# Two gated attention layers in one kernel: query sums, weight splits, last units and first weights in another order

### What does this kernel compute?

```python
def _L1_xattn_ref(hidden_states, cross_attention_states, attention_mask, Wq, Wk, Wv, Wo, q_norm_w, k_norm_w):
    ...
    q = _rmsnorm(q, q_norm_w)
    k = _rmsnorm(jnp.repeat(k, GROUPS, axis=1), k_norm_w)
    scores = jnp.einsum('bhqd,bhkd->bhqk', q, k) * scale
    probs = jax.nn.softmax(scores + attention_mask, axis=-1)
    out = jnp.einsum('bhqk,bhkd->bhqd', probs, v)
    return out.transpose(0, 2, 1, 3).reshape(bsz, q_len, H * HD) @ Wo.T
...
x = x + jnp.tanh(g_xattn[0]) * _L0_xattn_ref(_layernorm(x, axis=-1), ctx_4096, ...)
x = x + jnp.tanh(g_ffn[0]) * _L0_ffn_ref(_layernorm(x, axis=-1), ...)
x = x + jnp.tanh(g_xattn[1]) * _L1_xattn_ref(_layernorm(x, axis=-1), ctx_4096, mask_1x1xSxS2_ff0, ...)
x = x + jnp.tanh(g_ffn[1]) * _L1_ffn_ref(_layernorm(x, axis=-1), ...)
```

### What does the change do?

Four things move in `attend`; nothing is computed otherwise. `turn_sums` stands behind `weigh_values` on TensorE. VectorE splits the next unit's query weights ahead of its wait for `o_hi` and no longer behind it. In the last unit VectorE splits one output tile where it split three, one more ahead of the wait for `o_hi`, and the other two among the last additions; the second half of that unit's output product and its addition move behind the value product. And ScalarE rounds the first three weight tiles of a layer, which GpSimd did.

```diff
@@ gpsimd
             for j in range(LEAD):
-                weights(j)
+                if j >= SPLIT:
+                    weights(j)
@@ scalar
             act.activation(gate[:], gate_in[:], ACT.Tanh).then_inc(gated, 1)
+            for j in range(SPLIT):
+                act.wait_ge(w_load[j % RAW], (j // RAW + 1) * 16)
+                act.activation(w_flat(w_hi, j, j), w_flat(w_raw, j % RAW, j), ACT.Copy).then_inc(w_first_done, 1)
             act.wait_ge(consts, CONSTS)
@@ vector
             def split(j):
-                dve.wait_ge(w_hi_done, j + 1)
+                if j < SPLIT:
+                    dve.wait_ge(w_first_done, j + 1)
+                else:
+                    dve.wait_ge(w_hi_done, j - SPLIT + 1)
...
-                for j in output_tiles(u + 1)[:SPLIT]:
+                for j in output_tiles(u + 1)[:1]:
                     split(j)
                 if u >= HB:
                     accumulate(u - HB, 0)
                 remainder_turn(u, 2)
                 if NCH == 4:
                     remainder_turn(u, 3)
-                if u >= HB:
+                if HB <= u < NU - 1:
                     accumulate(u - HB, 1)
                 maxima(u + 2, 1)
+                for j in output_tiles(u + 1)[1:SPLIT - 1] + query_tiles(u + 1):
+                    split(j)
                 dve.wait_ge(o_hi_done, (u + 1) * O_COPIES)
...
-                for j in query_tiles(u + 1):
-                    split(j)
                 remainder_q(query_of(u))
+            accumulate(NU - 1 - HB, 1)
+            split(place["o", NU - 2])
             for u in range(NU - HB, NU):
                 for half in range(2):
                     accumulate(u, half)
-                for j in output_tiles(NU)[SPLIT:]:
-                    if u == NU - HB:
-                        split(j)
+                if u == NU - HB:
+                    split(place["o", NU - 1])
@@ tensor
-                if u >= HB:
+                if HB <= u < NU - 1:
                     outputs(u - HB, 1)
                 scores(u + 2, 1)
+                weigh_values(u)
+                if u == NU - 1:
+                    outputs(u - HB, 1)
                 if layer == 1 and k == 1 and u + HB < NU:
                     turn_sums(i + 1)
-                weigh_values(u)
                 queries(query_of(u))
```

More of the change, by code:

```diff
@@ L883, in attend @@
         w_load = [sem(f"w_load{slot}") for slot in range(RAW)]
+        w_first_done = sem("w_first_done")
         w_hi_done = sem("w_hi_done")
```

### Where does the old version spend its time?

One profiled execution on the slowest core, in us unless ns is written; L12 is line 12 of the kernel. 1 busy time (PEld: TensorE's weight loads), 2 busy tenths in 40 slices (PEclk: granted clock), 3 DMA queues, 4 the chain that ended last, 5 costly groups with the idle time before them and its releaser, 6 DMA issues. The chain is left out here.

```text
span 2701.8 us, 34845 instructions
## 1 busy us (share of the span) xinstructions
PE 2433.7 (90%) x13088; PEld 2231.2 (83%) x13088; DVE 1449.3 (54%) x2329; ACT 1066.5 (39%) x2434; POOL 954.3 (35%) x802
## 2 busy tenths in 40 slices
PE   8999999979998899999769688999999999998824
PEld 6888888678997698998569478999999999998723
DVE  6222222132302467667443446777777777776697
ACT  3222222132211566667210235555555555554323
POOL 3000000000002455564021075766776676665120
PEclk9999999989998799999889899999999999999657
DMA  6222222162232122222021022333333333322001
GB/s 202 71 71 70 71 70 60 40 211 79 92 94 87 57 77 87 90 83 67 16 71 40 29 86 76 99 103 102 99 96 105 96 104 97 106 83 80 6 0 49
DMA packets 159368, 217.54 MB, mean 81 GB/s; under 512 B 31510, under 2 KB 124082, under 8 KB 158178
## 3 DMA queue, kind: packets, MB, share of 16 engines
q1 hardware_dynamic: 159202, 215.33, 26.0%
HBM read 176.99 MB, written 38.29 MB: 80 GB/s over the span
## 5 line engine op out<-in xcount | busy, mean ns | idle before, releaser
L1062 POOL TENSOR_TENSOR attend_w_hi<-attend_w_raw,attend_one 128x1024 fp32r<-128x1024 f32 (+1 forms) x184 | 339.5, 1845 | 164.3 <-DMA attend_w_raw<-in_wo 84.3
L1234 DVE TENSOR_TENSOR attend_w_lo<-attend_w_raw,attend_w_hi 128x1024 fp32r<-128x1024 f32 (+1 forms) x184 | 255.1, 1388 | 154.2 <-POOL attend_w_hi L1062 153.6
L1371 PE MATMUL attend_ps_gemm<-normed_hi,attend_w_hi 128*128 128x400 f32 x704 | 244.9, 348 | 39.0 <-DVE attend_w_lo L1234 39.0
L1371 PE MATMUL attend_ps_gemm<-attend_o_hi,attend_w_hi 128*128 128x400 f32 x704 | 252.2, 358 | 7.3 <-issue 7.3
L1141 ACT ACTIVATE attend_p<-attend_p,attend_neg_max 100x361 f32<-100x361 f32 x256 | 150.9, 591 | 260.1 <-DVE attend_neg_max L1273 260.1
L1371 PE MATMUL attend_ps_gemm<-attend_o_lo,attend_w_hi 128*128 128x400 f32 x704 | 244.7, 348 | 0.0
L1371 PE MATMUL attend_ps_gemm<-attend_o_hi,attend_w_lo 128*128 128x400 f32 x704 | 244.4, 347 | 0.0
L1371 PE MATMUL attend_ps_gemm<-normed_lo,attend_w_hi 128*128 128x400 f32 x704 | 244.3, 347 | 0.0
L1371 PE MATMUL attend_ps_gemm<-normed_hi,attend_w_lo 128*128 128x400 f32 x704 | 243.2, 345 | 0.0
L301 DVE TENSOR_TENSOR context_k_square<-context_k_rows 128x512 f32<-128x512 f32 (+1 forms) x46 | 31.8, 692 | 346.6 <-ACT context_k_rows L226 346.5
L1150 ACT ACTIVATE attend_p<-attend_p,attend_exp_inv 100x361 f32<-100x361 f32 (+1 forms) x384 | 207.8, 621 | 0.0
(11 more groups left out here) (269 smaller groups left out, 6424.1 us busy)
## 6 DMA issues: line engine op xcount, KB each, us to landing
attend_w_raw<-in_wq SPq DMA_DIRECT2D x88, 512.0 KB, 4.3
attend_w_raw<-in_wo SPq DMA_DIRECT2D x64, 512.0 KB, 4.3
attend_w_raw<-in_wo SPq DMA_DIRECT2D x32, 384.0 KB, 3.6
context_ctx_raw<-in_ctxT SPq DMA_DIRECT2D x8, 1456.0 KB, 7.2
attend_k_raw<-scratch_k SPq DMA_DIRECT2D x64, 180.5 KB, 3.8
context_ctx_raw<-in_ctxF SPq DMA_DIRECT2D x22, 512.0 KB, 4.8
scratch_v<-context_v_out SPq DMA_DIRECT2D x44, 256.0 KB, 2.1
scratch_k<-context_kt_out SPq DMA_DIRECT2D x44, 256.0 KB, 5.1
```

What stands on the lines that cost most here:

```text
L1062: pool.tensor_tensor(hi, w_flat(w_raw, j % RAW, j), one[:hi.shape[0]].to_broadcast(hi.shape), ALU.mult).then_inc(w_hi_done, 1)
L1234: dve.tensor_tensor(w_flat(w_lo, j % SPLIT, j), w_flat(w_raw, j % RAW, j), w_flat(w_hi, j % SPLIT, j).bitcast(F32), ALU.subtract).then_inc ...
L1371: mm = pe.matmul(out, left[a](c), right[b](c), start=(c == 0 and a == b == 0), stop=(c == chunks - 1 and a == 1))
```

### How long did it take before?

| what | value |
|---|---|
| time, median of 3 runs | 2701.08 us |
| profiled execution, own time / span | 2703.54 us / 2701.8 us |
| TensorE (PE) busy, share of span | 2433.7 us, 90% |
| VectorE (DVE) busy | 1449.3 us, 54% |
| ScalarE (ACT) busy | 1066.5 us, 39% |
| GpSimd (POOL) busy | 954.3 us, 35% |
| layer 1, 1900 to 2100 us: PE busy, granted clock | 197.48 of 200 us, 1.00 |
| layer 0, 1260 to 1300 us: PE busy, granted clock | 33.06 of 40 us, 0.93 |
| layer 0, 1300 to 1310 us: PE busy, granted clock | 7.28 of 10 us, 0.59 |
| layer 1, 2460 to 2490 us: PE busy, granted clock | 23.84 of 30 us, 0.93 |

### What did the forecast say?

TensorE was taken to set the pace in both attention layers, with only its waits and slow clock to win. About 9, 14, 1.6 and 0 us summed to about 24 us (0.9%): 2677 us predicted, range 2670 to 2688.

### Faster or slower?

Change in run time: -1.7%.

The changed kernel takes 2656.42 us (median of 4 runs, 2654.9 to 2657.09) against 2700.97 us: a ratio of 0.9832, 95% interval 0.982 to 0.9844. Between the gate's tanh and the last addition, layer 0 takes 452.4 us instead of 475.7 and layer 1 938.0 instead of 960.5 (times of those instructions in the two traces): 23.3 and 22.5 us. That is 45.8 of the 47.9 us by which the spans of the two traces differ, so nearly all of it arose in `attend`.

What follows compares the result with a forecast made beforehand.

Steps and rivals of the forecast that it cites:

- the last units: End of each layer: without VectorE's waits for rounded tiles, 5 us less per layer plus some 2 each for clock; about 14.
- the sums behind the value product: Layer 1: of TensorE's 15 waits (12.1 us) for ScalarE's copied sums, 14 go and half the long one; about 9 us.
- the query split: VectorE's earlier split of query weights fills its idle time and moves no wait of TensorE by itself: 0.
- the first weights: Start of each layer: ScalarE rounds a tile in about 1.0 us, GpSimd in 1.87; TensorE starts 0.8 us earlier, 1.6 total.
- The clock: End of each layer: TensorE's clock, which sinks there, was expected to give some 2 us per layer.
- The long wait of 3.3 us: Early in layer 1, TensorE's one long wait for the copied sums; other waits lurk there, so half was counted.
- The way to the other side: VectorE waits for GpSimd's late query tile in nearly all of 90 units, 0.4 us each: 36 us, about 2713; slower 0.04.

### Why was the prediction too small?

The main cause of the measured 44.6 us is the order of work in VectorE's and TensorE's lists: instructions that had nothing to do with the next step stood, with their own waits, in front of it. Each part of the change made alone in the kernel before measured one share: the last units 17.7 us, the sums behind the value product 11.4 us, the query split 11.1 us, the first weights 6.1 us, 46.3 us together. The forecast counted 14, 9, 0 and 1.6.

**The query split was taken to move no wait of TensorE. This is the step that failed.** With the query split moved alone the kernel took 2691.64 us instead of 2702.71, 11.1 us less. The forecast said that the split, moved ahead of the output remainder, fills idle time of VectorE, and put it at 0 without pricing it in any unit. That holds in units in which TensorE has a query product to do behind the value product: it is 24 matmuls, one every 180 ns, about 4.3 us, and it covers VectorE's 1.2 us. Until layer 0's last query tile a unit in four has no query product, and in layer 1 the first has none. After such a unit TensorE goes straight to the turns of the next unit, the third of which needs a buffer that VectorE's first turn remainder frees; there the split of 1.22 us stood between the output remainder and the first turn remainder, and in layer 0 five units behind such a one were 1.25 us longer (11.74 against 10.49 us). With the split moved only in the units without a query product the kernel took 2692.07 us: 10.6 of the 11.1 us came, so it is this coverage, and not an earlier load of the tiles. The sign was in the profile before: TensorE waited 18.3 us, 14 times, for the turn remainders, the largest of its waits that recur in attention, and no term of the sum explained it. With the split moved alone these waits were 8.3 us, 9 times: 10.0 us less.

**The first weights were counted at 1.6 us, and were 6.1.** That ScalarE rounds a tile faster was right (1.06 us against 1.87, with 1.0 estimated). Missed was that GpSimd rounded the second tile while VectorE split the first: the split lasted 2.82 us beside it and 1.23 without it. With only the second tile on ScalarE the split was 1.22 us, and TensorE began 1.5 us earlier in layer 0. GpSimd's two roundings began at 845.5 and 847.3 us and took 1.89 us each, so the second ended at about 849.2; the split, begun at 847.50, ended 1.1 us after that, as if it had done most of its work then. The Trainium skill, in SBUF — State Buffer, section "SBUF: two separate sides", says that a VectorE operation with two inputs in SBUF and a GpSimd operation that reads SBUF share a port pair, which the one that starts first holds for its whole instruction. These times agree: GpSimd's second rounding began 0.16 us ahead of the split. The gain in the trace is 2.4 us in layer 0, which is the 0.8 and 1.6 us of the two terms. In layer 1 it is 3.4 us, of which not all belongs to the change: with the first tiles left to GpSimd, layer 1 was up to 2.3 us ahead at its first unit in three other traces.

**The last units were right in mechanism and somewhat small: 14 forecast, 17.7 measured.** In the last units VectorE's waits for GpSimd's rounded tiles, 3.85 us in layer 0, held up the remainders that the value product needs; without them TensorE's waits in layer 0's end fell from 7.8 to 2.2 us, 5.6 us, near the 5 expected. The clock was worth more than the 2 us counted for it there: the granted clock from 1300 to 1310 us had been 0.59 and was 1.00, and the end of layer 0 gained 9.0 us in all. Layer 1's end gained 7.7 us, 5.6 of them waits of TensorE, near the 7 counted.

**The sums were right in mechanism: about 9 forecast, 11.4 measured.** The forecast's own terms, 14 usual waits (12.1 - 3.3 = 8.8 us) and half of the long one (1.65 us), add up to about 10.5 us, not 9. With the turned sums alone behind the value product the recurring waits of 0.6 us vanished, and thirteen units of layer 1 became 0.68 us shorter each, 8.8 us. The long wait of 3.3 us in layer 1's unit 1 was counted half; that unit took 11.08 us instead of 13.54, so most of it came.

**The way to the other side came as a wait and not as a cost.** It was that VectorE would now wait for GpSimd's rounding of the query tile ahead of the output remainder, at 0.4 us in each unit. With the split moved alone it does wait, 1.07 us in each of 52 units of layer 1, longer than feared; but the units without sums kept their 14.0 us. TensorE is at the query product of about 4.3 us meanwhile.

The first units fall a little differently in every trace: three runs that changed nothing ahead of layer 1's first unit were 1.7 to 2.3 us ahead there, so the share of the first units is uncertain by about two us. The terms that recur (1.25 us in five units, 0.7 us in thirteen) are not touched by that.

### What carries over to other kernels?

An instruction that costs nothing in one unit can lie wholly on the path in the next: price it in the unit in which the limiting engine has the least other work, and look at recurring waits that the sum leaves unexplained. In an in-order list put a step with a late wait behind the steps whose operands are ready, and a tile that can be split later behind the remainder that the next product waits for. Where two engines work on neighbouring tiles, read each instruction's own length, since a merged row hides that one was held up by the other.

### What was not expected of the hardware?

A VectorE subtraction of two 128x1024 operands took 2.82 us while GpSimd rounded the next tile, and 1.22 us when ScalarE did. The reverse shows in the kernel before, at the end of layer 1: there the split began at 2477.80 us and took 1.22 us, and GpSimd's rounding, listed 0.01 us later, took 2.95 us where it usually takes 1.90.

```profile
2477.80 1.22 DVE L1234 TENSOR_TENSOR attend_w_lo<-attend_w_raw,attend_w_hi 128x1024 fp32r<-128x1024 f32 x1
...
2477.81 2.95 POOL L1062 TENSOR_TENSOR attend_w_hi<-attend_w_raw,attend_one 128x1024 fp32r<-128x1024 f32 x1
```

At the start of layer 1 it went either way: in two traces with the first tiles left to GpSimd, VectorE's first split began 0.22 and 0.35 us ahead of GpSimd's second rounding, and the split took 1.23 us and the rounding 2.76 and 2.63.
